# Three moves in the opening of a fused cross-attention block: weight loads and function table, context loads, last query projection

### Which function is being tuned?

```python
def _layernorm(x, axis=-1, eps=1e-05):
    m = jnp.mean(x, axis=axis, keepdims=True)
    v = jnp.var(x, axis=axis, keepdims=True)
    return (x - m) / jnp.sqrt(v + eps)

def _L0_xattn_ref(q, k, v, wq, bq, wk, bk, wv, bv, wo, bo):
    qh = (q @ wq + bq).reshape(b, -1, NH, D).transpose(0, 2, 1, 3)
    kh = (k @ wk + bk).reshape(b, -1, NH, D).transpose(0, 2, 1, 3)
    vh = (v @ wv + bv).reshape(b, -1, NH, D).transpose(0, 2, 1, 3)
    attn = jnp.einsum('bhqd,bhkd->bhqk', qh, kh) / SCALE
    score = jax.nn.softmax(attn, axis=-1)
    out = jnp.einsum('bhqk,bhkd->bhqd', score, vh)
    ...
    return out @ wo + bo

x = x + _L0_xattn_ref(_layernorm(x), ctx_1024, ctx_1024, ...)
x = x + _L0_attn_ref(_layernorm(x), ...)     # causal linear attention and an MLP
x = x + _L0_ffn_ref(_layernorm(x), ...)      # FFN with blockwise FP4 rounding
```

### What was edited?

The key and value weights and their biases are issued by SyncE, behind the first context load, and no longer by ScalarE; ScalarE runs a one-column Copy as its first activation, which draws the function table load to that place. In SyncE's order, the loads of context chunks 2 and 3 and of item 1's first chunk come ahead of the query stores of quarters 1, 2 and 3 instead of behind them. The last quarter's query projection, four column groups, moves from ahead of the last chunk's maxima steps to behind the third and the fourth of them, two groups each; ScalarE scales them behind the value copies.

```diff
+    def first_copy(act, src):
+        act.activation(bs_t[:, 0:1], src, ACT.Copy).then_inc(copied, 1)
+        act.wait_ge(copied, START + 1)
...
-    def project(pe, m):
+    def project(pe, m, groups=range(DC)):
...
-        for g in range(DC):
+        for g in groups:
...
             load_ctx(0, 0)
+            sp.wait_ge(q.w_loaded, START + 16)
+            sp.dma_start(raw[0][:], wk).then_inc(wk_loaded, 16)
+            sp.dma_start(raw[1][:], wv).then_inc(wv_loaded, 16)
+            sp.dma_start(bk_t[:], bk).then_inc(loaded, 16)
+            sp.dma_start(bv_t[:], bv).then_inc(loaded, 16)
             q.load_x(sp, 1)
             for m in range(B // MT):
+                if 0 < m < NKC - 1:
+                    load_ctx(0, m + 1)
+                if m == NKC - 1:
+                    load_ctx(1, 0)
                 q.store(sp, m)
...
-                if m + 1 < NKC:
-                    load_ctx(0, m + 1)
-            load_ctx(1, 0)
+                if m == 0:
+                    load_ctx(0, 1)
...
-            act.wait_ge(q.w_loaded, START + 16)
-            act.dma_start(raw[0][:], wk).then_inc(wk_loaded, 16)
-            act.dma_start(raw[1][:], wv).then_inc(wv_loaded, 16)
-            act.dma_start(bk_t[:], bk).then_inc(loaded, 16)
-            act.dma_start(bv_t[:], bv).then_inc(loaded, 16)
+            act.wait_ge(set_up, START + 1)
+            q.first_copy(act, one[:].rearrange("p a b -> p (a b)"))
             q.weights_hi(act)
...
-                if c:
+                if 0 < c < NKC - 1:
                     q.scaled_out(act, c)
                 for v in range(TPC if c < NKC - 1 else TPC - 2):
                     item(0, "v", c, v, 6 + v % 2)
                 if c < NKC - 1:
                     q.turned_hi(act, c + 1)
+                else:
+                    q.scaled_out(act, c)
...
-                if c:
+                if 0 < c < NKC - 1:
                     q.project(pe, c)
                 for v in range(TPC):
...
                     top(0, c * DC + v, scores)
                     if c < NKC - 1 or v < TPC - 2:
...
+                    else:
+                        q.project(pe, c, range(2 * v - 4, 2 * v - 2))
```

More of the change, by code:

```diff
@@ L143, in q_stage @@
     projected, q_ready, half_set = sc.sem("q_projected"), sc.sem("q_ready"), sc.sem("q_half_set")
+    copied = sc.sem("q_copied")
     stored = [sc.sem(f"q_stored{k}") for k in range(2)]
@@ L250, in q_stage @@
     q.half_set = half_set
+    q.first_copy = first_copy
     q.set_half, q.inverse_root = set_half, inverse_root
```

### Where does the old version spend its time?

One profiled execution on the slowest core, in us unless ns is written; L12 is line 12 of the kernel. 1 busy time (PEld: TensorE's weight loads), 2 busy tenths in 40 slices (PEclk: granted clock), 3 DMA queues, 4 the chain that ended last, 5 costly groups with the idle time before them and its releaser, 6 DMA issues.

```text
span 3525.7 us, 77853 instructions
## 1 busy us (share of the span) xinstructions
PE 3446.5 (98%) x32204; PEld 2690.5 (76%) x32204; DVE 1752.5 (50%) x3286; ACT 1109.8 (31%) x1282; POOL 2033.6 (58%) x1174
## 2 busy tenths in 40 slices
PE   7999999999999999999999999999999999999999
PEld 5777777777777777777777777777777788878887
DVE  5323333233332333333323333256888588789997
ACT  2233333333333333333333333342112322321111
POOL 2177877778677787786777867733444400023332
PEclk9999999999999999999999999999999999999999
DMA  3211110111110101111011011021112332320000
GB/s 123 75 40 34 37 34 28 43 34 37 34 43 29 46 28 43 34 37 34 28 43 35 36 34 46 26 88 41 48 51 83 126 99 98 127 70 25 22 20 18
DMA packets 83372, 174.64 MB, mean 50 GB/s; under 512 B 7185, under 2 KB 43153, under 8 KB 73873
## 3 DMA queue, kind: packets, MB, share of 16 engines
q1 hardware_dynamic: 82512, 168.14, 14.1%
q10 hardware_dynamic: 576, 2.10, 0.2%
HBM read 136.39 MB, written 33.82 MB: 48 GB/s over the span
## 4 chain that ended last, share of the span: by engine, by line
PE 88%; DVE 7%; issue 2%; ACT 1%; POOL 1%; DMA 1%; SPq 0%; ACTq 0%; DVEq 0%; POOLq 0%
PE a_bank L92 63%; PE a_bank L1251 7%; PE a_bank L1278 7%; PE a_bank L1266 6%; PE a_bank L1261 2%; DVE s_rden L571 1%; DVE s_am L531 1%; PE a_bank L2235 0%; DVE s_st L104 0%; PE a_bank L1297 0%; POOL s_rstd L419 0%; ACT x_probsT L1033 0%; DMA m_ff_src<-in_w_ff 0%; PE a_bank L2182 0%; DVE s_yT L562 0%
## 5 line engine op out<-in xcount | busy, mean ns | idle before, releaser
L1112 DVE TENSOR_REDUCE x_maxima<-a_bank 128x1 f32<-128x512 f32 x960 | 593.2, 682 | 1226.2 <-PE a_bank L1251 1226.2
L92 PE MATMUL a_bank<-x_wv,x_ctx 128*128 128x512 f32 x3072 | 747.7, 397 | 2.5 <-DVE x_maxima L1106 2.5
L92 PE MATMUL a_bank<-x_ctx,x_wk 128*128 128x512 f32 x3072 | 742.4, 396 | 1.7 <-POOL x_ctx L958 1.7
L858 POOL TENSOR_TENSOR x_pairs<-x_probsT 128x1024 f32<-128x1024 f32 x240 | 572.7, 2386 | 272.9 <-ACT x_probsT L1025 272.9
L92 PEld LDWEIGHTS a_bank<-x_wv,x_ctx 128*128 128x128 f32 x3072 | 565.9, 188 | 168.3 <-DVE x_maxima L1112 27.3
L92 PEld LDWEIGHTS a_bank<-x_ctx,x_wk 128*128 128x128 f32 x3072 | 565.3, 188 | 137.1 <-issue 13.8
L1025 ACT ACTIVATE x_probsT<-a_bank 128x2048 f32<-128x2048 f32 x240 | 451.7, 1882 | 329.1 <-PE a_bank L1266 329.1
L1018 ACT ACTIVATE x_v<-a_bank 128x512 f32<-128x512 f32 x256 | 152.9, 597 | 612.2 <-PE a_bank L92 612.2
L1014 ACT ACTIVATE x_k<-a_bank,x_bk 128x512 f32<-128x512 f32 x256 | 176.2, 688 | 483.6 <-PE a_bank L92 483.6
L958 POOL TENSOR_TENSOR x_ctx<-x_ctx_raw,x_ctx 128x2048 fp32r<-128x2048 f32 x64 | 296.2, 4628 | 5.0
L1251 PE MATMUL a_bank<-x_k,x_q_max 32*128 32x512 f32 x2048 | 283.6, 634 | 2.5 <-DVE x_maxima L1106 2.5
(11 more groups left out here) (204 smaller groups left out, 3978.4 us busy)
## 6 DMA issues: line engine op xcount, KB each, us to landing
x_ctx_raw<-in_ctx SPq DMA_DIRECT2D x64, 1024.0 KB, 5.0
m_ff_src<-in_w_ff SPq DMA_DIRECT2D x44, 192.0 KB, 2.5
wq_ff<-m_ff_dst SPq DMA_DIRECT2D x44, 192.0 KB, 1.9
m_w_raw<-in_w SPq DMA_DIRECT2D x32, 256.0 KB, 2.8
f_w_in<-wq_ff SPq DMA_DIRECT2D x22, 256.0 KB, 3.2
q_x<-in_x SPq DMA_DIRECT2D x16, 256.0 KB, 4.1
q_all<-q_out SPq DMA_DIRECT2D x16, 256.0 KB, 2.2
x_q_max<-q_all SPq DMA_DIRECT2D x16, 256.0 KB, 5.4
```

Of the source, the lines that this page charges most:

```text
L92: mm = pe.matmul(out, lhs[a], rhs[b], start=first and n == 0, stop=last and n == 2)
L858: eng.tensor_tensor(pairs[:], probs(i, s)[:, :, 0:2], probs(i, s)[:, :, 2:4], ALU.add).then_inc(paired, 1)
L1112: dve.tensor_reduce(maxima[:, c, g * HG + j:g * HG + j + 1], banks[:, j], AX.X, ALU.max).then_inc(maxed, 1)
```

### How long did it take before?

| | |
|---|---|
| median of 3 runs | 3529.54 us (3527.14 to 3530.04) |
| profiled execution | 3527.48 us, span 3525.7 us |
| TensorE (PE) busy | 3446.5 us, 98% of the span |
| GpSimd (POOL), VectorE (DVE), ScalarE (ACT) busy | 58%, 50%, 31% |
| PE busy from 0 to 20, 20 to 40, 100 to 120 us | 3.65, 15.59, 18.25 us |
| PE busy from 160 to 200 us | 35.04 us of 40.00, at a mean granted clock of 0.91 |
| granted TensorE clock from 20 to 40 us | 0.83; 1.00 from 40 to 160 us |
| ScalarE's function table load | 1.28 us, from 17.51 us on |

### Did it help?

Change in run time: -0.31%.

| | before | after |
|---|---|---|
| median | 3528.76 us (7 runs, 3526.76 to 3530.21) | 3516.67 us (7 runs, 3515.68 to 3520.27) |
| ratio | | 0.9969, 95% interval 0.9957 to 0.998 |
| span of the profiled execution | 3525.7 us | 3514.4 us |
| PE busy | 3446.5 us | 3443.4 us |
| waits of PE before the loop's first score | 15.4, 5.4, 1.7, 2.5, 2.5 us | 15.0, 2.8, 1.1 us |

The kernel became 12.1 us faster by the medians and 11.3 us by the two traces. PE (TensorE) does the same number of matmuls (32,204) in both, so the gain is time in which it waited or ran slowly.

A forecast was written before the change was run, and what follows sets the result against it. The prediction took TensorE, busy for 98% of the span, to bound the kernel, so time saved ahead of the loop reaches the end whole. Its terms, 2.8 + 1.75 + 6.1 = 10.6 us, gave 3519 us, between 3515 and 3523.5.

The forecast's parts named there:

- The start: Ahead of the first query projection: VectorE no longer waits for ScalarE's query weights, so the projection starts about 2.8 us sooner.
- VectorE's idle 2.88 us: At the start, from 16.6 us: VectorE's wait for ScalarE's high parts of the query weights, forecast to go.
- one cost that leaves: At the start: four DMA issues and the table load ahead of the query weights, both said to leave ScalarE's path.
- The third chunk: At the third chunk's keys: the 1.75 us wait for GpSimd's split goes, because the chunk's load comes sooner.
- some 20 us sooner: How much earlier the third chunk's context load, until then issued only behind the query stores, was said to come.
- The loop's door: End of the opening: moved projection groups cover two waits and keep the clock; net 5.0 + 2.0 - 0.9 = 6.1 us.
- The three parts: At the end of the opening: 5.0 us of waits covered, 2.0 us of clock kept, 0.9 us of new wait.
- The two waits of 2.48 us for row maxima: End of the opening: TensorE's waits for maxima, forecast to be covered by the moved groups, worth 5.0 us.
- The low clock: End of the opening: nine products take 4.21 us where twelve take 3.01; about 2 us lost, forecast to be won back.
- The new wait for ScalarE's last scaling: At the loop's start: the loop begins only when ScalarE has scaled the last group, forecast at about 0.9 us.
- The feared risk: Context loads hold query stores in SyncE's order; TensorE waits some 15 us before the loop: 3534 us; slower given 0.03.
- The sum of the terms: Total forecast gain ahead of the loop: 2.8 + 1.75 + 6.1 = 10.6 us, so 3519 us.

### Why was the prediction right, term by term?

**The main cause.** TensorE bounds the kernel, and the change took waits and slow-clock time off it ahead of the loop; the gain of 11.69 us at the loop's first score came through to the end of the trace as 11.3 us. About half of it, 5.78 us, arose at the loop's door (from the fourth chunk's keys to the loop's first score), where the last query projection now covers two waits of 2.48 us for row maxima and the clock stays up. With that move taken back the kernel took 3523.63 us instead of 3516.67, and the door 42.28 us instead of 36.81. With the projection moved alone the door was as short (36.85 us), but TensorE waited 9.59 us just behind it for item 1's context, and the kernel took 3534.34 us, slower than before; with that context load also put ahead of the last stores it took 3523.01 us. So the gain at the door is the projection's, and one context load's place decides whether it is kept. The other half is 3.93 us at the start (0.64 us of it a clock that rises sooner in the first projection, which varies from profile to profile) and 2.0 us at the third chunk. It comes with the moved weight loads and the early context loads: the changed kernel took some 6 us less than the kernel that lacks only them and the Copy (3523.01 us). How this divides between the two is read from the traces; no run has either of them by itself.

**The start: 2.8 us forecast, 3.9 us measured.** The forecast was that VectorE's idle 2.88 us, spent on ScalarE's late weights, would go whole. It did, and VectorE then ran without a gap. The size was short by 1.1 us, mostly for two reasons. VectorE began on its normalised rows 0.33 us earlier in the profile after; among four profiles with the old order of loads that start varies from 14.36 to 14.68 us, so the 0.33 us can't be put down to the change. And the first projection took 12.75 instead of 13.39 us, which is the clock's rise: in the kernel before the trace shows 6 of its 48 products in 2 us at a granted clock of 0.50 (25 to 27 us) and 11 at 1.00 (31 to 33 us). This varies too: the same products took 13.10, 13.90, 13.83, 12.78 and 12.48 us in the profiles of five other kernels. The wait itself varies as well. In three other kernels with the old order VectorE idled 4.59, 4.13 and 3.30 us there, because ScalarE's four DMA issues began later (14.94, 14.97 and 15.19 instead of 14.70 us) and in two of them took longer: they ended at 19.03, 18.45 and 17.85 instead of 17.51 us. These rows are from the one with the projection's move alone:

```profile
14.94 0.39 ACTq L1057 DMA_DIRECT2D x_raw<-in_xwk  x1
15.36 0.99 ACTq L1058 DMA_DIRECT2D x_raw<-in_xwv  x1
16.38 0.77 ACTq L1059 DMA_DIRECT2D x_bk<-in_xbk  x1
17.17 1.83 ACTq L1060 DMA_DIRECT2D x_bv<-in_xbv  x1
19.03 1.28 ACT L182 ACT_TABLE_LOAD   x1 [19.03 <-issue]
```

So one profile's 2.88 us was the lowest of four. Most of the time is the issues, and the table load stands behind them in ScalarE's order. The prediction named the two as one cost that leaves; the Copy that was to draw the load forward was superfluous, since in the changed kernel without it the load came at 5.90 us all the same. It took 1.28 us in every trace here. The Trainium skill, page "ScalarE: Activation LUTs", section "What ACT_TABLE_LOAD costs", gives about 1,283 ns for the load; the trace agrees with that.

**The third chunk: 1.75 us forecast, 2.0 us measured.** The wait went as forecast. The load was said to come some 20 us sooner; it was issued at 58.05 instead of 92.15 us, 34 us sooner, far more than the wait needed, so that error moved nothing.

**The loop's door: 6.1 us forecast, 5.78 us measured.** The three parts were right. The two waits of 2.48 us for row maxima are gone. The low clock, priced at 2.0 us, was read as a consequence of idling, and that is shown: in a kernel that filled both waits with eight products each that nobody reads, and in which the waits still ended with the reductions, the nine products behind them took 2.35 instead of 4.21 us and the door 2.3 us less. By subtraction the other 3.5 us of the 5.78 (5.78 - 2.26) come from the waits, against 5.0 - 0.9 = 4.1 forecast. The new wait for ScalarE's last scaling is 1.08 us instead of 0.9, so the waits alone give 4.96 - 1.08 = 3.88 us; the 0.4 us between the two is not accounted for.

**The step that was missing.** The prediction gave the context loads one use, the third chunk's wait, and saw in their new place mainly a risk, that they might hold the query stores back. It did not follow item 1's context load, which stood behind the last store. Before the change this load was issued at 170.59 us, and TensorE did not wait for it. With the projection later, that store is later, and the load with it: in the kernel with the projection's move alone it was issued at 182.02 us and split by 195.98 us, while TensorE wanted the chunk at 186.4 us, a wait of 9.59 us. The sum held only because the change moves this load too. That it came out without this step was luck: no term of the prediction asked for it. The feared risk did not arise: in the changed kernel the last quarter's first store was issued at 165.45 us, 0.02 us after ScalarE had finished its output, and at the loop's door TensorE waits only 1.08 us, for ScalarE's last scaling, which itself takes 0.69 us.

**Left open.** The sum of the terms was 10.6 us; by the traces they are 3.9, 2.0 and 5.8 us, together 11.7 us at the loop's first score. The medians give 12.1 us, with an interval of about 7 to 15 us, which cannot tell these sums apart. The start is the least certain term: the first chunk's keys start at 37.64, 38.87, 39.09 and 37.06 us in the four profiles with the old order of loads and at 33.71, 34.81 and 33.62 us in the three with the new one. The means are 4.1 us apart, single pairs 2.3 to 5.5 us.

### What carries over to other kernels?

When work is moved later to cover a wait, follow everything that stands behind its output in the queue of a load-issuing engine: here a store moved later took the next item's load with it, and what is a gain of 5.3 us with the load first was a loss of 5.8 us with the load behind. On a bounding engine price a short wait with the half-rate work that follows it, and check that with filler work, which removes the idling without removing the wait. A cost that comes from issue times on a busy queue should be read from more than one profile.

### What was not expected of the hardware?

Four DMA issues on ScalarE took 2.8, 4.1, 3.5 and 2.7 us in four profiles of the same order of issues (from 14.70 to 17.51, 14.94 to 19.03, 14.97 to 18.45 and 15.19 to 17.85 us), single ones between 0.39 and 1.83 us, and it was not always the same one that was slowest. A table load didn't wait with the activation that needs it: it ran at 5.90 us, 8.9 us ahead of that activation, in the changed kernel without the Copy.

The granted clock's row can miss a fall. In the kernel with the projection's move taken back, the first projection ran like this in the view of stretches (stretch, length, busy time of PE, PEld, DVE, ACT, POOL with instructions, granted clock, DMA share, GB/s):

```profile
25.00:27.00 2.00, 2.00 (x6) 1.52 (x6) 2.00 (x1) 0.27 (x1) 2.00 (x1) 1.00 0.00 0
27.00:29.00 2.00, 2.00 (x11) 1.64 (x10) 2.00 (x1) 0.42 (x1) 1.95 (x1) 1.00 0.33 100
```

The row says 1.00 in both, but PE started 6 products in the first and 11 in the second, about the ratio of its two levels. The kernel with the filled waits has the same near its start: 6 products from 29 to 31 us, at a clock given as 1.00. The Trainium skill, page "TensorE: Matmul & The Clock Gate", section "Seeing it yourself", says of the clock's trace events that they "have been **observed to be unreliable**"; this trace agrees. What the filled waits show therefore rests on the products' own times and starts.
